# Cross attention's batch end moved one turn later, its router sums moved to ScalarE, and bias products of the first attention moved ahead

## The diff under test

On VectorE the old residual function is cut in two: the division by the softmax sum, and the layernorm sums. Both come one turn later, around the scaling of the new batch's q and k; the add of x goes to GpSimd for six of eight batches. The mean squares of the coming batch are computed at the end of the turn before. The router logit of batches 0 to 5 is a product on GpSimd, summed by ScalarE with an accumulating copy; batches 6 and 7 stay on VectorE. On PE the second half of the transposes of the old batch's output comes after the transposes of q and k, and the products of the coming batch come before it. The doubling of X moves from VectorE to ScalarE. The maximum of a router row becomes a function of its own, called just ahead of the ranks as before. In the first attention the bias products stand first and are two of 512 columns instead of one of 512 and two of 256.

```diff
-            def turn(new, old):
-                if old:
-                    norm_tail(*old, 4)
-
-            staggered(pool, turn)
+            def routed(b):
+                if b == 0:
+                    pool.wait_ge(w5_in, 96)
+                elif b > 1:
+                    pool.wait_ge(S["F_logit"], b - 1)
+                pool.drain()
+                pool.tensor_tensor(F["junk"][:, b % 2, :], X[:, b, :], wr, ALU.mult).then_inc(S["A_by"], 1)
+
+            for b in range(B):
+                j, p = divmod(b, 2)
+                if b < B - 2:
+                    pool.wait_ge(S["A_div"], B + b + 1)
+                    pool.tensor_tensor(R[:, p, :], X[:, b, :], crossed(p), ALU.add).then_inc(S["A_x_bias"], 1)
+                norm_tail(j, p, 4)
+                if b < B - 2:
+                    routed(b)
...
+            def mean_squares(j, p):
 
                 dve.wait_ge(S["E_sq"], nth(j, p))
                 dve.tensor_reduce(msq[:, p, :], WK[2][:, p, 0:512].rearrange("p (h d) -> p h d", d=D2), AX.X, ALU.add)
                 dve.drain()
                 dve.tensor_scalar(msq[:, p, :], msq[:, p, :], RMS_EPS, None, ALU.add)
+
+            def inverse_roots(j, p):
                 dve.drain()
                 inv_sqrt(msq[:, p, :], rms[:, p, :], rec[:, p, :])
+
+            def normalise_qk(j, p):
...
-            def residual(j, p):
+            def heads_divided(j, p):
                 dve.wait_ge(S["E_o"], nth(j, p))
                 o = PS[:, 4 * p + 2:4 * p + 4, :].rearrange("p k (h d) -> p (k h) d", d=PAD)
                 dve.reciprocal(rec[:, p, 0:H2], o[:, :, D2])
                 dve.drain()
-                att = WK[3][:, p, H2 * PAD:H2 * PAD + C]
-                dve.tensor_tensor(att.rearrange("p (h d) -> p h d", d=D2), o[:, :, 0:D2],
-                                  rec[:, p, 0:H2].unsqueeze(2).broadcast_to([P, H2, D2]), ALU.mult)
-                dve.drain()
-                r_free(j, p, 4)
-                dve.tensor_tensor(R[:, p, :], X[:, j * 2 + p, :], att, ALU.add)
+                dve.tensor_tensor(crossed(p).rearrange("p (h d) -> p h d", d=D2), o[:, :, 0:D2],
+                                  rec[:, p, 0:H2].unsqueeze(2).broadcast_to([P, H2, D2]), ALU.mult).then_inc(S["A_div"], 1)
+
+            def row_stats(j, p):
+                if j == PAIRS - 1:
+                    dve.drain()
+                    r_free(j, p, 4)
+                    dve.tensor_tensor(R[:, p, :], X[:, j * 2 + p, :], crossed(p), ALU.add)
+                else:
+                    dve.wait_ge(S["A_x_bias"], nth(j, p, before=B))
                 ln_stats(j, p, 4)
 
-            def copy_kT(j, p):
-                for i in range(2):
-                    dve.wait_ge(S["E_kT"], nth(j, p, 2, i + 1))
-                    dve.tensor_copy(ET(p, 2 + i), bank(p, 2 + i).bitcast(BF16)).then_inc(S["E_kT_sb"], 1)
+            def copy_kT(j, p, i):
+                dve.wait_ge(S["E_kT"], nth(j, p, 2, i + 1))
+                dve.tensor_copy(ET(p, 2 + i), bank(p, 2 + i).bitcast(BF16)).then_inc(S["E_kT_sb"], 1)
...
+            def turn(new, old, coming):
+                older = divmod(2 * old[0] + old[1] - 1, 2) if old and old != (0, 0) else None
+                if new and new != (0, 0):
+                    inverse_roots(*new)
+                if older and new:
+                    heads_divided(*older)
                 if new and new != (0, 0):
                     normalise_qk(*new)
-                if new is None:
-                    for b in range(EARLY, B - 1):
-                        logit(b)
-                    diagonals(range(EARLY, B - 1))
+                if older and new:
+                    row_stats(*older)
+                if coming:
+                    mean_squares(*coming)
+                if new:
+                    copy_kT(*new, 0)
+                    copy_kT(*new, 1)
+                    if new == (PAIRS - 1, 1):
+                        heads_divided(*old)
+                        row_stats(*old)
+                else:
                     dve.wait_ge(S["F_got"], 16)
+                    highest(0, EARLY, F["row"])
                     ranks(0, EARLY, F["row"])
                     picks(0, EARLY)
-                if old:
-                    residual(*old)
-                if new:
-                    copy_kT(*new)
-                    b = 2 * new[0] + new[1] - 2
-                    if b == 0:
-                        dve.wait_ge(w5_in, 96)
-                    if 0 <= b < EARLY:
-                        logit(b)
-
-            staggered(dve, turn)
+                    logit(B - 2)
+                    dve.wait_ge(S["F_logit"], B - 1)
+                    diagonals(range(EARLY, B - 1))
+                    heads_divided(*old)
+                    row_stats(*old)
+
+            staggered_ahead(turn)
...
-            dve.tensor_scalar(F["R"], X[:, :, :], 2.0, None, ALU.mult)
...
+            def logit(b):
+                if b == 0:
+                    act.wait_ge(w5_in, 96)
+                act.wait_ge(S["A_by"], B + b + 1)
+                act.activation(F["junk"][:, b % 2, :], F["junk"][:, b % 2, :], ACT.Copy, accum_out=F["raw"][:, b:b + 1])
+                act.drain()
+                act.activation(F["logit"][:, b:b + 1], F["raw"][:, b:b + 1], ACT.Identity, bias=br).then_inc(S["F_logit"], 1)
+
             def turn(new, old, coming):
+                b = 2 * old[0] + old[1] - 2 if old else -1
                 if old:
                     exponentials(*old, 0)
+                    if new is None:
+                        logit(b)
                     exponentials(*old, 1)
                     copy_oT(*old, 0)
                 if new and new != (0, 0):
...
                     copy_oT(*old, 1)
                 if coming:
                     xt_copy(*coming, "E")
+                if new and b >= 0:
+                    logit(b)
+                if coming:
                     squares(*coming)
                 if new:
                     copy_qT(*new)
 
             staggered_ahead(turn)
 
+            act.wait_ge(normed, 1 + 5 * B)
...
+            act.activation(F["R"][:, 0:B - 1, :], X[:, 0:B - 1, :], ACT.Copy, scale=2.0)
...
+                if b == SUMMED:
+                    pe.wait_ge(w7_in, 80)
+                if b >= SUMMED:
+                    for lo in (0, 2 * C):
+                        pe.matmul(qkv_ps[:, lo:lo + 2 * C], scale_rows[:, b, :], bias_rows[:, lo:lo + 2 * C],
+                                  start=True, stop=False, skip_group_check=True)
                 for lo, w in ((0, qkv_sign[:, :, 0:512]), (512, qkv_sign[:, :, 512:768]), (768, k_sign)):
                     if b == 0 and lo == 768:
                         pe.wait_ge(w_signed, 2)
                     for k in range(KC):
                         last = pe.matmul(qkv_ps[:, lo:lo + w.shape[2]], xqT[:, b, k, :], w[:, k, :],
-                                         start=(k == 0), stop=(k == KC - 1 and b < SUMMED))
-                    if b == SUMMED:
-                        pe.wait_ge(w7_in, 80)
-                    if b >= SUMMED:
-                        last = pe.matmul(qkv_ps[:, lo:lo + w.shape[2]], scale_rows[:, b, :], bias_rows[:, lo:lo + w.shape[2]],
-                                         start=False, stop=True)
+                                         start=(k == 0 and b < SUMMED), stop=(k == KC - 1), skip_group_check=b >= SUMMED)
...
-            def transpose_o(j, p):
-                for i in range(2):
-                    pe.wait_ge(S["E_oT_sb"], nth(j, p, 2, i + 1))
-                    for g in range(4):
-                        last = pe.transpose(bank(p, 2 + i)[:, g * P:(g + 1) * P], OT(p)[:, (4 * i + g) * P:(4 * i + g + 1) * P], ident)
-                last.then_inc(S["E_o"], 1)
+            def transpose_o(j, p, i):
+                pe.wait_ge(S["E_oT_sb"], nth(j, p, 2, i + 1))
+                for g in range(4):
+                    last = pe.transpose(bank(p, 2 + i)[:, g * P:(g + 1) * P], OT(p)[:, (4 * i + g) * P:(4 * i + g + 1) * P], ident)
+                if i:
+                    last.then_inc(S["E_o"], 1)
 
             def turn(new, old, coming):
                 if old:
...
                         pe.wait_ge(S["E_oT_sb"], nth(*old, 2, 1))
                     turn_x(*coming, 4, "E")
                 if old:
-                    transpose_o(*old)
+                    transpose_o(*old, 0)
                 if coming:
+                    if old:
+                        pe.wait_ge(S["E_oT_sb"], nth(*old, 2, 2))
                     context_keys(*coming)
                     cross_queries(*coming)
                 if new:
                     transpose_qk(*new)
+                if old:
+                    transpose_o(*old, 1)
```

More of the change, by code:

```diff
@@ L279, in build @@
         F["row"] = WK[3][:, 0, 1280:1280 + EARLY * P].rearrange("p (t b) -> p b t", b=EARLY)
-        F["junk"] = w[:, 512:768]
+        F["junk"] = w[:, 256:768].rearrange("p (b n) -> p b n", b=2)
```

(55 more changed lines are left out.)

## The computation

```python
# block 1 (quantised attention): q, k, v from sign weights, with a bias
qkv = einsum(round(x / x_scale * 127), sign(w)) * (x_scale * w_scale / 127) + b

# block 5 (cross attention, 32 heads of 8, context of 128 tokens a batch)
q = rmsnorm(heads(x @ Wq.T)); k = rmsnorm(heads(ctx @ Wk.T)); v = heads(ctx @ Wv.T)
attn = softmax(q @ k.T * 8 ** -0.5)
x = layernorm(x + heads_joined(attn @ v))

# block 6 (only the top 16 of 128 tokens of a batch get the MLP)
logits = (x @ Wr + br)[..., 0]
weights, idx = top_k(logits, 16)
h = gelu(x[idx] @ W1 + b1) @ W2 + b2
x = layernorm(x + (x with softmax(weights) * h added at idx))
```

## Baseline

| | |
|---|---|
| median of 3 runs | 645.34 us (642.64 to 645.95) |
| the profiled execution's own time | 643.19 us |
| its span | 641.4 us |
| busy in the span: PE, DVE, ACT, POOL | 571.5, 448.2, 260.9, 319.4 us |
| one turn of cross attention, 550.50 to 562.00 us: PE, DVE, ACT, POOL busy | 10.17, 10.09, 8.33, 2.29 us of 11.50 |
| the seven turns' ends on GpSimd | 514.0 to 595.5 us |
| from there to the last store | 595.5 to 641 us |

### Its profile

How to read it: one execution, slowest core, us unless ns; L and a number is a source line. 1 busy time by engine, 2 the same in 40 slices (tenths; PEclk the granted TensorE clock), 3 DMA queues, 4 the chain that set the end, 5 groups by cost and what they waited for, 6 DMA issues and landing times.

```text
span 641.4 us, 11486 instructions
## 1 busy us (share of the span) xinstructions
PE 571.5 (89%) x4062; PEld 458.3 (71%) x4062; DVE 448.2 (70%) x977; ACT 260.9 (41%) x762; POOL 319.4 (50%) x387
## 2 busy tenths in 40 slices
PE   2899999976989899997889999999999899988783
PEld 1777777766887566554788898898888577766672
DVE  6999999999784622222776776776664478888946
ACT  3534444332424233331053443443443468676420
POOL 0246886677441277683576766766765122121201
PEclk9899999997979999999899999999999999999867
DMA  6300000351005135313000003300000000001001
GB/s 249 92 20 18 17 17 18 100 229 70 18 26 182 29 107 190 106 34 96 19 18 18 1 16 102 130 2 2 1 2 0 10 9 19 11 10 18 2 2 65
DMA packets 15926, 33.28 MB, mean 52 GB/s; under 512 B 3181, under 2 KB 12301, under 8 KB 14973
## 3 DMA queue, kind: packets, MB, share of 16 engines
q1 hardware_dynamic: 13517, 26.38, 12.6%
q0 software_dynamic: 2208, 6.03, 3.0%
q10 hardware_dynamic: 144, 0.14, 0.1%
HBM read 27.39 MB, written 5.14 MB: 51 GB/s over the span
## 4 chain that ended last, share of the span: by engine, by line
PE 49%; issue 20%; DVE 12%; POOL 7%; POOLq 6%; ACT 3%; DVEq 2%; DMA 1%
PE PS L2133 8%; PE PS L2091 6%; PE PS L1808 4%; PE PS L2001 4%; PE PS L2107 3%; PE PS L1793 3%; PE PS L1851 2%; ACT WK L1651 2%; POOL X L574 2%; PE PS L2022 2%; PE PS L2117 1%; PE PS L1777 1%; POOL back_dram L668 1%; PE PS L1750 1%; PE PS L2020 1%
## 5 line engine op out<-in xcount | busy, mean ns | idle before, releaser
L1436 ACT ACTIVATE WK<-PS 128x256 f32<-128x256 f32 (+4 forms) x158 | 64.9, 450 | 75.4 <-PE PS L2117 14.4
L2091 PEld LDWEIGHTS PS<-XT,big 128*128 128x128 f32 x512 | 61.3, 196 | 9.9 <-DVE WK L1264 6.2
L2091 PE MATMUL PS<-XT,big 128*128 128x128 f32 x512 | 65.5, 283 | 2.9 <-DVE WK L1237 2.4
L1651 ACT ACTIVATE WK<-PS,nmx 128x64 f32<-128x64 f32 (+1 forms) x128 | 41.5, 357 | 64.7 <-DVE nmx L1272 64.7
L2133 PE MATMUL PS<-big,WK 128*128 128x256 f32 x256 | 56.7, 380 | 0.7 <-ACT WK L1436 0.7
L570 POOL TENSOR_TENSOR ve<-mv,const 128x1 f32<-128x1 f32 x16 | 3.0, 189 | 102.1 <-DVE mv L769 102.1
L2133 PEld LDWEIGHTS PS<-big,WK 128*128 128x128 f32 x256 | 48.0, 190 | 7.7 <-ACT WK L1436 1.5
L715 POOL TENSOR_TENSOR WK<-WK 128x512 f32<-128x512 f32 x32 | 41.1, 1286 | 19.1 <-DVE WK L1264 19.1
L1264 DVE TENSOR_TENSOR WK<-PS,const 64x512 f32<-64x512 f32 x64 | 44.1, 688 | 0.9
L1808 PE MATMUL PS<-WK,const 128*128 128x256 f32 x192 | 42.4, 379 | 0.0
L309 POOL TENSOR_TENSOR WK<-down 128x320 f32<-128x320 f32 x32 | 22.0, 719 | 41.0 <-DVE WK L862 40.9
(11 more groups left out here) (333 smaller groups left out, 1415.2 us busy)
## 6 DMA issues: line engine op xcount, KB each, us to landing
gu_w<-in_gu_w SPq DMA_DIRECT2D x1, 3528.0 KB, 11.3
WK<-taps_dram SPq DMA_DIRECT2D x16, 128.0 KB, 3.0
WK<-in_expert_down_w SPq DMA_DIRECT2D x1, 2048.0 KB, 7.5
big<-in_wq SPq DMA_DIRECT2D x1, 2048.0 KB, 7.7
big<-in_wo SPq DMA_DIRECT2D x1, 2048.0 KB, 8.5
signs<-back_dram SPq DMA_DIRECT2D x8, 256.0 KB, 2.8
down<-in_ctxE SPq DMA_DIRECT2D x1, 1536.0 KB, 11.2
x_dram<-X SPq DMA_DIRECT2D x8, 128.0 KB, 1.7
```

The lines of the kernel that those rows point to most:

```text
L1436: return act.activation(dst, src, ACT.Copy)
L1651: last = act.activation(weights(i)[:, n * w:(n + 1) * w], PS[:, k, n * w:(n + 1) * w], ACT.Exp, bias=nmx[:, b % 2, h:h + 1], scale=D1 ** - ...
L2091: last = pe.matmul(item_ps(2 + i)[:, n * T:(n + 1) * T], wq[:, k, c:c + D1], XT[:, b % 2, k, :], start=(k == 0), stop=(k == KC - 1))
```

## Measured

About level: a run takes 0.44% less time than it did.

The changed kernel took 641.45 us (median of 20 runs, 639.78 to 644.45), the kernel before, in as many runs, 644.42 us. The ratio is 0.9956, with an interval from 0.9940 to 0.9971: 2.8 us faster (1.9 to 3.9), where 7.4 us were forecast. The profiled execution took 640.92 us.

A forecast was written before the change was run, and what follows sets the result against it. The prediction took VectorE to set the pace in cross attention, with PE and ScalarE close behind. Gains of 5.0 (turns), 0.6 (after them) and 1.8 us (first attention) sum to 7.4, from 645.34 to 638.0 us, range 634.0 to 643.0.

The forecast's parts named there:

- the 5.6 us that were counted: Cross attention: 5.0 us from seven turns plus 0.6 us from VectorE's chain after them.
- one of three turns that gain 0.5 us each: Cross attention: the three turns without a logit gain about 0.5 us each, the four with one 0.9 to 1.0.
- VectorE's chain after the turns: After cross attention's turns: chain about as long, with ranks, two late residuals and a logit reordered; 0.6 us counted as gain.
- The strongest way to the other side: Tail: added GpSimd work and later batch end slow VectorE or delay the last two layernorms; about 648 us.
- The doubling of x: After the turns: 1.13 us leaves VectorE, part of which would have covered a wait for PE; 0.6 us counted.
- The steady turn: Cross attention: a turn falls from 11.37 to about 10.4 us as logit (0.63) and residual add (about 0.46) leave VectorE.
- PE's own limit: Cross attention: PE and ScalarE must pass from exponentials to squares to query copies in the same 10.4 us.
- The bias products: First attention: one 256-column product of 0.28 us and two operand-shape switches fall away; 0.3 us per batch, 1.8 for six.

## Review

### Why the prediction was wrong

The time came out 2.8 us faster, not 7.4. The last turn of cross attention and the tail after it (from the last batch's exponentials to the last write on VectorE) were not read as places of their own, and the turns in the middle gained less than was counted.

**The main cause: the end of cross attention gave back what its turns gained.** With the cross attention part alone the kernel took 643.52 us against 643.58 for the kernel before, a ratio of 1.0003 (0.9985 to 1.0020). Up to the last turn the changed kernel's trace is 585.70 - 518.18 = 67.52 us shortened to 580.71 - 516.32 = 64.39 us, 3.1 us gained. The last turn lost 1.4 us and the tail 1.1 us, and 0.4 us went at the start, where the exponentials follow the last projection of the attention before after 6.6 us instead of 6.2. That leaves 0.2 us. Against the 5.6 us that were counted (5.0 for seven turns, with 0.3 held back, and 0.6 for the tail), the first six turns fell short by 1.7 us, the last turn by 1.9 and the tail by 1.7, and the 0.4 at the start was not in the sum.

**The prediction counted the last turn as one of three turns that gain 0.5 us each. It grew from 10.92 to 12.34 us.** It is the only turn that starts a batch and has none coming. With the output's second transposes moved behind those of q and k, PE was idle for 2.37 us instead of 1.30; the granted clock then fell to 0.50, the lower level, and the 32 transposes took 3.41 us instead of 1.95. With 8 extra products of the identity in that gap of the changed kernel, and nothing else edited, the transposes took 1.95 us, the turn 10.67 us, and the kernel 639.18 us against 643.77 for the kernel before, a ratio of 0.9919 (0.9896 to 0.9943) where the changed kernel has 0.9956 (0.9940 to 0.9971). The Trainium skill, in "TensorE: Matmul & The Clock Gate", section "HAM oscillation — how this bites in real kernels", describes a case of this: a wait between stretches of products throttles TensorE again, and the next stretch starts slow. The traces agree in kind, in both kernels that have the 2.37 us gap. The waits of the page's example are longer than this one, and here the measurement decides.

**The prediction held that VectorE's chain after the turns stays about as long and gains 0.6 us. It lost 1.1 us.** Of that, 0.6 us lie ahead of the last batch's division and 0.4 in the up products of the last block. Two terms were misread. (The strongest way to the other side had named a later batch end that lengthens the tail. It came, but the sum had nothing for it.)

- The division and the layernorm sums of the seventh batch moved from ahead of the last key copies to behind them. Their 2.04 us now stand on the chain to the router, where only two logits of 0.63 us left. From the last exponentials to the last batch's division it is 602.65 - 593.05 = 9.60 us instead of 605.60 - 596.62 = 8.98. With the old order of PE and VectorE in that turn alone, cross attention without the bias products took 641.21 us instead of 643.52, a ratio of 0.9959 instead of 1.0003, though the clock fell there too, and the stretch to the last division was 8.41 us instead of 9.58. This is shown by the runs; the edit moved PE's transposes and VectorE's batch end together, so it does not price them apart.
- The doubling of x was to bring 0.6 of its 1.13 us. From the picks of the group before to the last batch's comparison of ties it is 3.51 us before (610.79 to 614.30) and 3.48 us after (607.87 to 611.35). The doubling had covered a wait for PE, which does a group of gathers ahead of the last router row; in its place VectorE now waits 1.02 us. This is read from the traces; no run tried it.

The up products took 6.11 us instead of 5.67, for the clock was down a little longer. In the six other traces they took 5.34 to 6.17 us, so this part moves with where the clock falls. It was longest in the two kernels with the 2.37 us gap, 6.11 and 6.17 us, but with one trace of each it is not shown to follow from it.

**The steady turn was forecast at 10.4 us and was 10.67, from 11.37.** The logit and the residual add did leave VectorE. But the first six turns gained 0.24, 0.41, 0.71, 0.69, 0.36 and 0.72 us, 3.1 in all, where two of about 0.5 and four of 0.9 to 1.0 were counted, 4.8 in all. In each turn in which GpSimd multiplies for the router, one VectorE instruction beside that product is held up. The timeline after, with the GpSimd product first:

```profile
548.82 0.68 POOL L758 TENSOR_TENSOR WK<-X,big 128x256 f32<-128x256 f32 x1 [0.16 <-issue]
549.08 0.50 DVE L1206 TENSOR_TENSOR rec<-rec,msq 128x64 f32<-128x64 f32 x1
```

and the same VectorE instruction in a turn without such a product:

```profile
527.67 0.23 DVE L1206 TENSOR_TENSOR rec<-rec,msq 128x64 f32<-128x64 f32 x1
```

The hold is 0.27 us, as much as the forecast missed. It is not the only thing in the way of 10.4 us: the first two turns have no such product and took 10.65 and 10.75 us. In the first the chain runs over ScalarE and PE for most of the turn, and in the second VectorE had 0.43 us of issue time. PE is busy for 10.14 to 10.16 us of a steady turn and waits 0.39 us for ScalarE ahead of the value products, so an estimate from these rows puts PE's own limit at about 10.5 us; the prediction named this limit but placed it at 10.4. The strongest way to the other side had named GpSimd slowing VectorE, but as a loss in the tail. The Trainium skill, in "GPSIMD Engine Reference", section "Specifications", says that GpSimd shares its SBUF interfaces with VectorE and contends with VectorE instructions that have two SBUF inputs. The trace agrees: the held instruction reads two. It takes 0.50 us in the four turns where it runs beside the product; in the last turn the instruction before it, which also reads two, takes 0.71 us instead of 0.23. No run removed the product, so the cause is argued from its timing, not shown by an edit. One turn, the fifth of the seven, took 11.01 us; it has 0.43 us of issue time on VectorE and stays unexplained.

**The bias products were right in kind, and their price was in part luck.** The forecast was 0.3 us a batch, 1.8 us, as if a product of 0.28 us fell away. No column falls away: two products of 256 columns, 0.28 us each, become one of 512, which takes 0.38 us, so the products' own times give 0.18 us; the rest goes with the order of the products, and no run takes the two apart. With the bias products moved and nothing else, five batches of the first attention, from the first to the last start of its value sums, shrank from 89.1 to 86.9 us, 0.44 us a batch, 2.6 us for six. The kernel with them alone took 641.19 us against 643.58, 2.0 us (1.0 to 3.1). That is most of the 2.8 us that the whole change brought, while the forecast gave three quarters of the gain to cross attention. In time the 1.8 us forecast lies within the measured interval.

### What to carry to other kernels

A turn that repeats tells what a reordering is worth in the middle; the first and the last turn have to be read on their own, for there the work that filled the waits is missing. When PE work is moved behind a dependence, look for the wait it leaves in the turn that has nothing else to run: here it grew by 1.07 us, the clock fell behind it, and that cost 1.46 us more on the transposes alone. Work moved to a later turn ends up, for the last batches, in front of the next stage, so the end may want the old order where the middle wants the new one.

### What the runs showed of the hardware

- Extra work made a kernel faster: 8 products whose result nobody reads, 2.05 us of PE time, took the ratio from 0.9956 (0.9940 to 0.9971) to 0.9919 (0.9896 to 0.9943).
- An idle time of PE of 1.30 and 1.31 us in this place left the clock at 1.00 through the transposes in two kernels, and one of 1.39 us in a third; 1.59 and 2.37 us were followed by 0.50. How much work went ahead differs between them, so this gives no limit.
- The same 16 products of the shared gates took 5.00 us in two profiles and 6.3 to 7.0 us in six, whether or not the bias products were moved. A lead of 1.4 us in one trace can be lost to the clock in a stage that the change does not touch, and only timed pairs say what it was worth.
- The tail splits the same way in all eight traces: 26.8 us, the stretch to the last division (8.01 to 9.76 us) and the up products (5.34 to 6.17 us, in part at the lower clock).
